# Projection, merge and first-stage order of a gated linear-attention and FFN kernel: more gate and query buffers, earlier FFN weights, merges on both halves

**Profiler page.** One profiled execution on the slowest core, in us unless ns is written; L12 is line 12 of the kernel. 1 busy time (PEld: TensorE's weight loads), 2 busy tenths in 40 slices (PEclk: granted clock), 3 DMA queues, 4 the chain that ended last, 5 costly groups with the idle time before them and its releaser, 6 DMA issues. The chain is left out here.

```text
span 245.3 us, 4290 instructions; the slowest of 8 cores (237.2 to 245.3 us)
## 1 busy us (share of the span) xinstructions
PE 202.4 (83%) x1413; PEld 146.4 (60%) x1413; DVE 173.2 (71%) x475; ACT 128.9 (53%) x244; POOL 96.0 (39%) x198
## 2 busy tenths in 40 slices
PE   7569884667848977999999997797993899999971
PEld 2263542523625756775875674675882796897851
DVE  5712799989997979465855979989884864266332
ACT  2234999704911356954568862957460755531630
POOL 8260011280006888886888857000073003220110
PEclk9955898577989999999999999999999589999999
DMA  5994130440070223547400255300046000002021
GB/s 140 272 307 149 44 88 22 81 98 0 3 169 5 43 43 82 183 69 149 134 3 1 90 122 93 88 0 0 3 64 197 0 0 4 0 3 86 0 88 44
DMA packets 32595, 18.18 MB, mean 74 GB/s; under 512 B 26876, under 2 KB 28860, under 8 KB 32572
## 3 DMA queue, kind: packets, MB, share of 16 engines
q1 hardware_dynamic: 32572, 17.90, 28.7%
HBM read 15.43 MB, written 2.46 MB: 73 GB/s over the span
## 5 line engine op out<-in xcount | busy, mean ns | idle before, releaser
L1022 DVE SCALAR_TENSOR_TENSOR cacc<-bank,cwt,cacc 128x256 f32<-128x256 f32 (+3 forms) x72 | 39.9, 567 | 7.7 <-ACT cacc L839 6.5
L547 PE MATMUL bank<-xnT,wt 128*128 128x259 f32 (+1 forms) x96 | 36.9, 522 | 4.4 <-DMA wt<-in_wa 3.2
L547 PEld LDWEIGHTS bank<-xnT,wt 128*128 128x128 f32 x96 | 19.2, 213 | 14.7 <-issue 7.9
L475 POOL TENSOR_TENSOR QT<-QT,er 128x512 f32<-128x512 f32 x8 | 10.1, 1268 | 32.7 <-PE bank L585 29.5
L362 POOL TENSOR_TENSOR blkt<-xall,c 128x126 f32<-128x126 f32 (+22 forms) x31 | 11.2, 361 | 22.6 <-DMA c<-diag 20.4
L558 PE MATMUL bank<-wg,xnT 128*128 128x512 f32 x32 | 18.3, 701 | 0.0
L639 PE MATMUL bank<-T,BP 128*64 128x64 f32 x128 | 9.9, 236 | 7.8 <-DVE T L1077 5.4
L639 PEld LDWEIGHTS bank<-T,BP 128*64 128x64 f32 x128 | 8.8, 149 | 10.2 <-DVE T L1077 6.4
L624 PE MATMUL bank<-wot,outs 128*128 128x256 f32 x64 | 14.8, 380 | 0.0
L499 POOL TENSOR_TENSOR fo<-fx,nhalf 128x8 f32<-128x8 f32 x4 | 6.6, 1642 | 19.6 <-DVE fx L1122 19.6
L839 ACT ACTIVATE cacc<-bank,cwt 128x256 f32<-128x256 f32 (+1 forms) x24 | 13.1, 544 | 1.3 <-PE bank L547 0.3
(11 more groups left out here) (231 smaller groups left out, 544.5 us busy)
## 6 DMA issues: line engine op xcount, KB each, us to landing
wt<-in_wa SPq DMA_DIRECT2D x4, 512.0 KB, 5.3
wg<-in_wgate SPq DMA_DIRECT2D x4, 512.0 KB, 6.3
wot<-in_wo SPq DMA_DIRECT2D x4, 512.0 KB, 4.3
wt<-in_wa SPq DMA_DIRECT2D x4, 256.0 KB, 3.4
diag<-BP SPq DMA_DIRECT2D x16, 64.0 KB, 2.1
blkB<-diag SPq DMA_DIRECT2D x4, 256.0 KB, 4.0
c<-diag SPq DMA_DIRECT2D x4, 256.0 KB, 3.8
U<-tri_d SPq DMA_DIRECT2D x16, 64.0 KB, 2.6
```

The source lines that it names most:

```text
L475: pool.tensor_tensor(q, q, er[i][:, :], ALU.mult).then_inc(C["qt"].sem(n), 1)
L547: mm = pe.matmul(bank("P", t, n)[:, 0:SEQ - lo], wt[:, t, kk, :], xnT[:, kk, lo:SEQ], start=(kk == 0), stop=(kk == KD - 1))
L1022: dve.scalar_tensor_tensor(a, b, cwt[:, n, t, 3 - d:4 - d], a, ALU.mult, ALU.add).then_inc(C["conv"].sem(n), 1)
```

**Starting point.**

| what | value |
|---|---|
| median of 3 runs | 246.23 us (246.01 to 247.08) |
| the profiled execution's own time | 247.04 us |
| span of its slowest core, which the profile shows | 245.3 us |
| TensorE matmul busy | 202.4 us (83%) |
| VectorE busy | 173.2 us (71%) |
| ScalarE busy | 128.9 us (53%) |
| GpSimd busy | 96.0 us (39%) |
| mean granted TensorE clock of that core | 0.923 |

**Reference program.**

```python
xn = _layernorm(x)                                    # x: (4, 512, 256)
qkv = _causal_dwconv_silu(xn @ qkv_w.T, conv_w)       # 16 query heads, 4 key heads, 4 value heads, 128 wide
q, k = _l2norm(q) * 128 ** -0.5, _l2norm(k)
alpha = exp(log_sigmoid(xn @ gk_w.T) / 16); beta = sigmoid(xn @ b_w.T)
# for every token and head, a state S of 128 x 128:
S = S * alpha; delta = (v - k @ S) * beta; S = S + outer(k, delta); o = q @ S
o = o * rsqrt(mean(o * o) + eps) * out_norm_w * silu(xn @ g_w.T)
s = o @ o_w.T
g = silu(ffn(xn))    # ffn: weights rounded to -1, 0, 1 by their mean magnitude; sigmoid(xn w1) * (xn w2), then w3
return x + s * g
```

**Change tried.** The gate buffer SG gets one tile for each of the four groups and the query buffer QT three in place of two, and the scratch for dynamic DMA is set to 8 KB from 16. The weights of the FFN are loaded ahead of the query weights, and their mean magnitudes are made one matrix at a time. x is loaded in four pieces; the reciprocal root of the layer norm is one GpSimd power in place of VectorE's Newton steps; the casts of constants move from ScalarE to GpSimd; TensorE multiplies zeros 26 times in place of 18 ahead of the first stage, and twice at each of the new filler stages (W0 to W7). In the merges, the products of the two halves of a group's 16 units go to the lower and the upper 64 partitions of one bank, so that there are four stages of 16 products in place of five of 8, 16, 16, 16 and 8; one of VectorE's transposes there becomes a copy on GpSimd. All orders and the map of the banks are new (of the orders only TensorE's is shown).

```diff
-NEWTON = 3
-WARM = 18
+WARM = 26
+FILL = 2
...
 ORDER = dict(
     pe="""
-        XT0.0 XT1.0 Zlin.0 P0.0 Zsum.0 P1.0 P2.0 Zrow.0 P3.0 P4.0 GR.0 TK.0 P5.0 P0.1 P1.1 E0.0 E1.0 E2.0 E3.0
-        Fsum0.0 QR0.0 QR1.0 TK.1 GR.1 G0.0 E0.1 P2.1 G1.0 TV.0 E1.1 E2.1 E3.1 Fu0.0 P3.1 P4.1 P5.1 TV.1 Fu1.0
-        P0.2 Fu2.0 Fu3.0 Fu4.0 SQ0.0 Fu5.0 P1.2 QK0.0 Fd0.0 QR0.1 Fd1.0 SQ1.0 Lc0.0 QR1.1 SQ0.1 Mb.0 TK.2 Mc.0
-        E0.2 GR.2 Md.0 E1.2 P2.2 E2.2 E3.2 Rb0.0 P3.2 Rd0.0 Lf1.0 Ra1.0 QK1.0 QK0.1 Rb1.0 SQ1.1 QR0.2 QR1.2
-        Rd1.0 QK1.1 P4.2 Ra2.0 G0.1 Rb2.0 P5.2 Rc2.0 Rd2.0 Lc0.1 Ra3.0 Mb.1 Rb3.0 Mc.1 Rc3.0 P0.3 Md.1 P1.3
-        Rb0.1 P2.3 G1.1 TK.3 Rd0.1 E0.3 E1.3 E2.3 E3.3 Ra1.1 QR0.3 GR.3 Rb1.1 QK0.2 SQ0.2 Rd1.1 TV.2 G0.2 Ra2.1
-        Lf1.1 Lc0.2 Mb.2 OT0.0 Rb2.1 OT1.0 Mc.2 Rc2.1 Rd2.1 QK1.2 Md.2 G1.2 Rb0.2 Ra3.1 P3.3 Rd0.2 TV.3 Lf1.2
-        Rb3.1 Ra1.2 Rc3.1 OUT0.0 SQ1.2 Rb1.2 OUT1.0 Rd1.2 QR1.3 P4.3 P5.3 Ra2.2 Lc0.3 Mb.3 Rb2.2 Mc.3 Rd2.2 Md.3
-        Rc2.2 Rb0.3 OT0.1 SQ0.3 OT1.1 Rd0.3 Ra3.2 Ra1.3 QK0.3 QK1.3 Rb1.3 Lf1.3 Rd1.3 Rb3.2 SQ1.3 Ra2.3 Rc3.2
-        Rb2.3 OUT0.1 Rd2.3 Rc2.3 OUT1.1 Ra3.3 G0.3 Rb3.3 OT0.2 OT1.2 Rc3.3 OUT0.2 OUT1.2 G1.3 OT0.3 OT1.3 OUT0.3
-        OUT1.3""",
+        XT0.0 XT1.0 W3.0 Fsum0.0 P0.0 P1.0 P2.0 P3.0 Zlin.0 P4.0 P5.0 Fsum1.0 P0.1 TK.0 Zsum.0 GR.0 P1.1 Zrow.0
+        Fsum2.0 G0.0 G1.0 E0.0 E1.0 QR0.0 TK.1 QR1.0 E2.0 E3.0 W7.0 P2.1 Fu0.0 Fu1.0 E0.1 GR.1 E1.1 Fu2.0 E2.1
+        E3.1 TV.0 P3.1 P4.1 P5.1 W5.0 P0.2 Fu3.0 Fu4.0 Fu5.0 W1.0 SQ0.0 P1.2 Fd0.0 QR0.1 QK0.0 SQ1.0 QK1.0 Fd1.0
+        QK0.1 QR1.1 TK.2 QK1.1 Lc0.0 P2.2 E0.2 E1.2 Ld0.0 GR.2 Le0.0 E2.2 E3.2 SQ0.1 Lf0.0 Rb0.0 G0.1 W4.0 Rd0.0
+        SQ1.1 TV.1 QR0.2 Ra1.0 QR1.2 W2.0 P3.2 Rb1.0 Rd1.0 P4.2 TV.2 Ra2.0 P5.2 P0.3 Rb2.0 E0.3 Lc0.1 E1.3 Rc2.0
+        E2.3 Ld0.1 E3.3 Rd2.0 Le0.1 Ra3.0 P1.3 Rb3.0 P2.3 Lf0.1 P3.3 W0.0 TK.3 Rb0.1 Rc3.0 Rd0.1 GR.3 Ra1.1 G1.1
+        QK0.2 QK1.2 Rb1.1 P4.3 Rd1.1 SQ0.2 Lc0.2 G0.2 Ra2.1 OT0.0 Ld0.2 Rb2.1 OT1.0 Le0.2 P5.3 Rd2.1 Rc2.1 Lf0.2
+        OUT0.0 Rb0.2 G1.2 Rd0.2 TV.3 OUT1.0 Ra3.1 G0.3 Rb3.1 Ra1.2 Rc3.1 QK0.3 Rb1.2 QK1.3 Rd1.2 Lc0.3 QR0.3
+        QR1.3 SQ1.2 Ra2.2 Ld0.3 Rb2.2 Le0.3 Rc2.2 Lf0.3 SQ0.3 Rb0.3 Rd2.2 Rd0.3 OT0.1 OT1.1 Ra1.3 Ra3.2 SQ1.3
+        Rb1.3 Rb3.2 Rd1.3 OUT0.1 Ra2.3 Rc3.2 Rb2.3 OUT1.1 Rc2.3 Rd2.3 OT0.2 Ra3.3 OUT0.2 Rb3.3 OT1.2 W6.0 Rc3.3
+        OUT1.2 G1.3 OT0.3 OT1.3 OUT0.3 OUT1.3""",
...
-        QT, SG, BP = two("QT", NQ * CW), two("SG", NQ * CW), two("BP", NC * CW)
+        BP = two("BP", NC * CW)
+        QT, SG = ([sb(f"{name}{j}", [P, NQ * CW]) for j in range(n)] for name, n in (("QT", 3), ("SG", 4)))
...
-                def ffn_weights(*_):
-                    sp.dma_start(raw[0].rearrange("p (k f) -> p k f", k=KD), w1t.rearrange("(k p) f -> p k f", k=KD)).then_inc(f_w, 16)
-                    sp.dma_start(raw[1].rearrange("p (k f) -> p k f", k=KD), w2t.rearrange("(k p) f -> p k f", k=KD)).then_inc(f_w, 16)
-                    sp.dma_start(w3[:, 0:FM - 1], w3t[0:(FM - 1) * P].rearrange("(m p) d -> p m d", p=P)).then_inc(f_w, 16)
-                    sp.dma_start(w3[0:FR, FM - 1], w3t[(FM - 1) * P:F]).then_inc(f_w, 16)
-                    sp.dma_start(xown[:, :].rearrange("p (t d) -> p t d", d=D), x[PRE:SEQ].rearrange("(t p) d -> p t d", p=P)).then_inc(s_own, 16)
-
-                sp.dma_start(xall[:, :].rearrange("p (t d) -> p t d", d=D), x.rearrange("(t p) d -> p t d", p=P)).then_inc(s_x, 16)
+                for t in range(NC):
+                    sp.dma_start(X[t], x[t * P:(t + 1) * P]).then_inc(s_x[t], 16)
                 sp.dma_start(cs[:, :], cst[:, 0:C_ALL]).then_inc(s_c, 16)
                 kv_weights(0, 0, 0)
                 sp.dma_start(cwt[:], cw).then_inc(s_taps, 16)
                 sp.dma_start(bgs[:], bgk).then_inc(s_bg, 16)
-                sp.dma_start(c0[:, :], cst[:, C_ALL:C_END]).then_inc(s_c0, 16)
+                sp.dma_start(raw[0].rearrange("p (k f) -> p k f", k=KD), w1t.rearrange("(k p) f -> p k f", k=KD)).then_inc(f_w[0], 16)
+                sp.dma_start(raw[1].rearrange("p (k f) -> p k f", k=KD), w2t.rearrange("(k p) f -> p k f", k=KD)).then_inc(f_w[1], 16)
+                sp.dma_start(w3[:, 0:FM - 1], w3t[0:(FM - 1) * P].rearrange("(m p) d -> p m d", p=P)).then_inc(f_w[2], 16)
+                sp.dma_start(w3[0:FR, FM - 1], w3t[(FM - 1) * P:F]).then_inc(f_w[2], 16)
                 q_weights(0, 0, 0)
+                sp.dma_start(c0[:, 0:C_END - C_ALL], cst[:, C_ALL:C_END]).then_inc(s_c0, 16)
                 sp.dma_start(wv[:, :], onw).then_inc(s_bg, 16)
                 gate_weights(0, 0, 0)
+                sp.dma_start(xown[:, :].rearrange("p (t d) -> p t d", d=D), x[PRE:SEQ].rearrange("(t p) d -> p t d", p=P)).then_inc(s_own, 16)
...
+                def copy_turned(n, p, _):
+                    wait(pool, C["tt"], n, 1)
+                    wait(pool, C["x64"], n - 1, 2)
+                    if n == 0:
+                        pool.wait_ge(s_init, INIT)
+                    t32, t64 = (t[0:32, :].rearrange("p (u t) -> p u t", t=64)[:, :, 0:32] for t in (T32, T64))
+                    pool.tensor_copy(t64, t32).then_inc(C["tc"].sem(n), 1)
+
+                def cast_constants(*_):
+                    pool.wait_ge(s_c0, 16)
+                    pool.tensor_copy(GX[:], c0[:, C_IND - C_ALL:C_IND - C_ALL + CW].unsqueeze(1).to_broadcast([P, NC, CW])).then_inc(s_cast, 1)
...
+                pool.wait_ge(s_init, 3)
+                pool.wait_ge(s_ln, LN_DONE)
+                pool.tensor_tensor(lnr[:, :], lnv[:, :], nhalf[:, 0:NC], ALU.pow).then_inc(s_lnr, 1)
...
+                def halves(t):
+
+                    return [t[64 * c:64 * c + 64].rearrange("p (j t) -> p j t", j=8) for c in range(2)]
+
+                def lc(n, p, _):
                     wait(pe, C["tt"], n, 2)
-                    wait_bank(pe, "Lc", c, n)
...
+                    to = halves(bank("Lc", 0, n))
...
+                        for c in range(2):
+                            mm = pe.matmul(to[c][:, j], unit(BP[p], 8 * c + j, P, 64, P), unit(T32, 8 * c + j, 64, 0, 64),
+                                           start=True, stop=True)
+                            if j == 7:
+                                mm.then_inc(C["x32"].sem(n), 1)
...
-                def lc_ld(n, p, _):
-
-                    lc_ready(n, p, 1)
-                    ld_ready(n, p, 0)
+                        for c in range(2):
+                            mm = pe.matmul(to[c][:, j], unit(X32[c], j, 64, 0, 64), odd_blocks(U[p], 8 * c + j),
+                                           start=True, stop=True)
+                            if j == 7:
+                                mm.then_inc(C["z32"].sem(n), 1)
...
+                def abs_totals(n, p, j):
+                    pe.wait_ge(f_sum, (1, 2, 4)[j])
...
+                def filler(n, p, k):
+
+                    wait_bank(pe, "W", k, n)
+                    for _ in range(FILL):
+                        pe.matmul(bank("W", k, n)[:, :], zb[:, 0:P], zb[:, :], start=True, stop=True)
+
                 pe.wait_ge(s_warm, 1)
                 for _ in range(WARM):
-                    pe.matmul(total[:, :], parts[0][:, 0, 0:P], parts[0][:].rearrange("p k t -> p (k t)"), start=True, stop=True)
...
                 def gate(n, p, i):
                     wait(act, C["gp"], n, i + 1)
-                    wait(act, C["fs"], n - 2, i + 1)
-                    act.activation(SG[p][:, i * CW:(i + 1) * CW], bank("G", i, n)[:, :], ACT.Silu).then_inc(C["gate"].sem(n), 1)
+                    act.activation(SG[n][:, i * CW:(i + 1) * CW], bank("G", i, n)[:, :], ACT.Silu).then_inc(C["gate"].sem(n), 1)
...
-    nc = bacc.Bacc("TRN2", target_bir_lowering=False, num_devices=1)
+    nc = bacc.Bacc("TRN2", target_bir_lowering=False, num_devices=1, dynamic_dma_scratch_size=8192)
```

More of the change, by code:

```diff
@@ L251, in attention_kernel @@
         bst, mv = sb("bst", [P, 6 * NC]), sb("mv", [P, 2 * NC])
-        newton = [sb(f"newton{j}", [P, NC]) for j in range(4)]
+        lnv, lnr = sb("lnv", [P, NC]), sb("lnr", [P, NC])
         zs, na, ez, spl = (sb(f"softplus{j}", [P, NC * 32]) for j in range(4))
@@ L301, in attention_kernel @@
         s_eg, s_rows = sem("decays_ready"), sem("rows_stored")
-        f_w, f_sum, f_tot, f_lo = (sem(x) for x in ("ffn_w_loaded", "abs_sums", "abs_totals", "split_low"))
+        f_w = [sem(f"ffn_w{j}_loaded") for j in range(3)]
+        f_sum, f_tot, f_lo = (sem(x) for x in ("abs_sums", "abs_totals", "split_low"))
         f_thr, f_below, f_q = (sem(x) for x in ("thresholds_ready", "far_below_marked", "ternary_ready"))
@@ L312, in attention_kernel @@
             ku=2, tkp=1, kn=1, tvp=1, vn=1, grp=1, gr=1, ep=NC, e=NC, bp=NC, qkp=NQ, pt=NQ, qrp=NQ, eq=NQ, qt=NQ,
[L313 removed]
+            gate=NQ, tt=3, tc=1, x32=2, xe32=2, z32=2, u64=2, uc=2, x64=2, xe64=2, z64=2, uf=2,
             o2=NQ, sr=NQ, fx=1, nf=1, fs=NQ, otp=NQ, ot=NQ, outp=NQ).items()}
@@ L332, in wait_freed @@
                 name, j, n, _ = use
```

(93 more changed lines are left out.)

233 lines of the change are left out of this document (78 added, 155 removed).

**Forecast.** Bounds: a chain of small steps in the first 30 us, VectorE and TensorE in the middle, TensorE in the last 45 us. 246.2 - 5 - 3 - 0.5 gives about 238 us, range 230 to 244.

**Outcome.** New time over old: 0.9736, so faster.

| what | before | after |
|---|---|---|
| median of five runs each, same chip | 247.08 us (246.01 to 249.52) | 241.56 us (239.34 to 246.14) |
| ratio after to before | | 0.9736, 95% interval 0.9674 to 0.9797 |
| the profiled execution's own time | 247.04 us | 239.78 us |
| span of its slowest core | 245.3 us (core 2) | 237.6 us (core 7) |
| TensorE, VectorE busy | 202.4, 173.2 us | 197.9, 174.6 us |

The change made the kernel 2.6% faster. Ratios leave out slow executions (one die longer at a lower clock, or a time over 1.5% above the kernel's fastest), the medians do not; where too few are left for a ratio, single times are given. VectorE is busy as long as before, ScalarE and GpSimd longer, so on these engines the gain is idle time that went away, not work. TensorE is busy 4.5 us less, at a higher granted clock.

The account below looks back on a forecast made before the run.

Parts of the forecast that it names:

- TensorE's clock: Start: rival cause named with the experiments, TensorE's higher clock with the zero products feeding it; no size or chance given.
- First stage: First 30 us: idle time and reduced clock shrink, projections go before the decays' chain; 5 us, nearly all kept.
- the casts' move: First stage: constant casts leave ScalarE, which delayed the copy of the transposed x; about 1.5 us.
- The root's 1 us: First stage, normalization of x: one power in place of the Newton steps saves about 1 us.
- The clock's part: First stage: TensorE's 16.3 us busy become about 10.8 at full clock; at most 5.5 us, half counted.
- kept, since VectorE is the full engine behind: Behind the first stage: VectorE gets its convolutions earlier, so nearly all of the 5 us is kept.
- Tail: TensorE's last stretch: a gate projection and the query-key products, 1.72 us each, move to earlier idle time; about 3 us.
- Merges: Each group's merge: one stage fewer, less than 1 us, because evacuating both halves waits for all 16 products.
- The way to the other side: FFN weights delay query weights, GpSimd's work delays decays and merges; group 3 inversions end later, about 249 us; slower 0.08.
- the tail's gain: TensorE's last stretch: about 3 us from products moved to earlier idle time with four gate buffers.

**Why the time fell as forecast, though not by the steps forecast.**

The kernel took 0.9736 of the time before (interval 0.9674 to 0.9797), where 238 of 246.2 us, 0.967, was forecast. The main cause that the traces show: VectorE's work is moved ahead of group 0's blocks, into time in which it was idle, and a new written order behind the blocks, with one load issued early, lets that count. Up to group 0's inverses VectorE is idle for 14.1 us in place of 20.6, while it is busy for 64 in place of 61, and the inverses are out 3.9 us earlier (82.0 to 78.1): the blocks come 4.3 us later, and the stage from them to the inverses is 8.2 us shorter. None of the parts tried by itself makes this gain:

| what was run | ratio to before | group 0's inverses out | VectorE idle until then |
|---|---|---|---|
| before | 1 | 82.0 us | 20.6 us |
| the whole change | 0.9736 | 78.1 us | 14.1 us |
| before, with the new first stage | 1.0236 | 89.1 us | 25.9 us |
| the same with group 1's decay rows loaded early | 1.0344 | 89.8 us | 26.7 us |
| before, with these rows loaded early | 1.0033 | 81.8 us | 20.5 us |
| the whole change, with these rows loaded late | 1.0063 | 85.9 us | 22.2 us |
| new first stage and order up to group 0's merge, old ones behind | none (255.1 and 256.39 us) | 78.2 us | 13.7 us |

In the table the median of VectorE's busy time until the inverses lies between 61 and 64 us everywhere; the waits differ far more. The PSUM page of the Trainium skill ("PSUM — Partial Sum Buffer", Engine vs sequencer instructions) says that the queues of ScalarE, VectorE and GpSimd are strictly first in, first out. The traces agree: with the new first stage under the old order VectorE stood 7.1 us at a step of the inverse whose blocks were still on their way through DRAM, with a convolution step ready to run behind it.

A rival stays open: TensorE's clock. Up to group 0's inverses the median of the granted clock over the cores rose from 0.81 to 0.90, and on the one core that kept 0.83 the inverses came at 80.9 us, 1.1 ahead of the median before, against 76.8 on the core at 0.94. So much of the 3.9 us goes with the clock, which works in the stretch up to group 0's blocks (49.7 us at 0.83, 46.3 at 0.96); no run took out the products of zeros. The clock alone does not do it: with the one load late the median was 0.87 and the inverses came at 85.9 us. Nor does the shorter stage behind the blocks go with the clock (30.5 us at 0.91, 31.3 at 0.84, against 38.6 before).

Point by point:

- **First stage, 5 us, nearly all kept.** The term has about the right size (3.9 us by group 0's inverses), but a part of its reasons failed. It supposed that the decays come no later. They come 7.1 us later (rows stored at 37.5 us, 30.4 before), and group 0's blocks 4.3 us later. Of the parts that were named, the casts' move came as counted (1.5 us): the copy of the transposed x starts 1.5 us earlier, median over the cores. The root's 1 us did not come: on core 2 the power let the normalization begin 1.6 us earlier (8.21 us in place of 9.78), but one of its four steps took 2.79 us in place of 0.41 (it ran while GpSimd cleared two buffers), and the transposes start 0.8 us later. The clock's part, half of 5.5 us, has about the size that the cores show (3.4 us between granted 0.83 and 0.96). The first key tile is 8.3 us earlier and about 9 us of VectorE's work with it. The step that failed is "kept, since VectorE is the full engine behind", as a reason by itself: the first stage alone, under the old order, made the kernel 2.4% slower. Group 0's blocks came 5.9 us later there, and the stage behind them took 39.8 us in place of 38.6 although VectorE had less to do in it, because the rounding work (5.25 us) no longer filled the round trip through DRAM. The new order fills that trip with group 1's work, and then the moved work counts: the stage from group 0's blocks to its inverses takes 30.4 us in place of 38.6.
- **Tail, 3 us.** The products are worth what was counted or more: with the gate projection and the query-key products of the last group put back late, the kernel after took 0.9934 of the time before in place of 0.9736, some 4.9 us more. But the tail, the stretch from group 3's inverses to the end, fell by only 1.7 us (64.4 to 62.7), and most of that goes with the clock: on the cores granted 0.98 or more in it, it took 62.0 us in place of 62.6. With the products late the two cores at 1.00 took 65.3 and 65.7 us. So the rest of the new order costs there nearly the 3 us that the products give.
- **Merges, under 1 us.** Probably wrong in sign for the path. From the first transpose of group 3's merge to the first ready inverse it takes 13.0 us in place of 10.9, though the last inverse is ready after 13.6 in place of 21.4. The chain over the chunks needs the first one first. Put alone into the kernel before, the merges made it 6.8% slower. What they are worth inside the new order was not tried, so that they are what costs time in the tail is argued, not shown.
- **The way to the other side,** the later decays and no earlier group 0, was half right: the decays and blocks are later. But the FFN weights and the casts, which were named, are not what the trace of core 2 shows as the main reason: the written order puts the decays' first products behind four projections, so that they start at 23.28 us in place of 14.49. That the end is not later is due to the order behind them.
- **The buffers.** With two gate buffers and the old scratch the kernel after takes the same time (239.72 against 239.78 us, one execution each). The forecast gave the tail's gain to the four gate buffers; it does not need them. The third query buffer was not tried alone.

That the forecast time was near is in part luck, because the terms' errors cancel: a first stage that is worth less than nothing under the old order, an order that was not counted as a cause at all, and a tail term of which the rest of the order takes most back. "Perfetto Trace Analysis" of the Trainium skill (Optimization Strategy) advises interleaving regimes when the most contended engine changes over time, and finding what blocks each gap of that engine. The traces agree: of VectorE's 20.6 idle us before, 15.8 lay ahead of group 0's blocks, and of the 6.5 that were won 5.0 lay there.

Open is what the 0.6 us between group 0's and group 3's inverses consist of: 2.2 us are won up to group 2's blocks and 2.3 lost up to group 3's.

**What to carry to other kernels.**

Work that looks misplaced in a hand-written order may be the filling of a wait: before moving it, read from the timeline which round trip it covers, and put other ready work there in the same step. On an engine that takes its work in order, ask of each wait what ready work stands behind it, and on a shared queue of transfers what each load stands behind: one load moved ahead of four other transfers was worth 3%, but only where the engines' order could use it. A lead at one stage is a gain only if the next stages are ordered for it.

**What was not expected of the hardware.**

A step of VectorE stood still while GpSimd cleared a buffer. Core 2 after, then core 2 and core 3 before:

```profile
8.11 0.99 POOL L537 MEMSET X<- 128x512 f32 x2
8.21 3.75 DVE L1196 TENSOR_SCALAR xall<-xall,mv,lnr 128x256 f32<-128x256 f32 x4 [1.20 <-POOL lnr L535]
9.04 1.81 POOL L537 MEMSET U<- 128x2048 f32 x1
```

```profile
5.66 1.81 POOL L534 MEMSET U<- 128x2048 f32 x1
...
6.23 1.26 DVE L1221 TENSOR_SCALAR newton<-mv 128x4 f32<-128x4 f32 x1
```

```profile
8.11 0.17 DVE L1221 TENSOR_SCALAR newton<-mv 128x4 f32<-128x4 f32 x1
```

After, on all eight cores, one of the four normalizations took 2.79 us and the others 0.39 to 0.40; the clearings on core 2 end at 10.85 us, and the slow step at about 11.0. Before, the small step took 0.17 us on the four cores that began it after the clearing's end (7.47 us), and 0.90 to 1.30 on the four that began it earlier, where it ended at 7.49 to 7.50. The change put these clearings right behind the power, in the way of the normalization that the power was to bring forward; putting them elsewhere was not tried.

In the last output projection TensorE's clock fell on some cores only: the 16 products took 4.86 to 5.30 us on cores 4, 6 and 7, and 3.62 us on the five others. Timeline of core 7 and then of core 0 after, the same 16 products:

```profile
228.21 5.30 PE L627 MATMUL bank<-wot,outs 128*128 128x256 f32 x16
```

```profile
224.04 3.62 PE L627 MATMUL bank<-wot,outs 128*128 128x256 f32 x16
```

Windows of core 7, the 4.2 us ahead of the products and the first 2.2 us of them, then the same of core 0:

```profile
224.00:228.20 4.20, 2.27 (x11) 1.09 (x10) 2.19 (x8) 1.28 (x2) 1.44 (x1) 1.00 0.38 125
228.20:230.40 2.20, 2.20 (x8) 1.76 (x7) 0.00 (x0) 0.69 (x1) 0.00 (x0) 0.51 0.00 0
```

```profile
219.80:224.00 4.20, 2.27 (x11) 1.06 (x10) 2.19 (x8) 1.28 (x2) 1.47 (x1) 1.00 0.38 125
224.00:226.20 2.20, 2.20 (x12) 1.95 (x11) 0.00 (x0) 0.69 (x1) 0.00 (x0) 1.00 0.00 0
```

In the 4.2 us ahead of the products both cores did the same (2.27 us busy at the full 2.4 GHz), yet core 7 then ran at half of it, 1.2 GHz, and core 0 did not. It costs 1.7 us near the end of the slowest core. So what TensorE did right ahead of the stretch did not by itself tell which core would slow down.
